# Unread matrix products in TensorE's gaps, and a last group finished four quarters a step, in a one-core ConvNeXt-like block

### What does this kernel compute?

```python
x = x + _L0_conv_ref(_ln_c(x), Wf, bf, Wv, bv, Wp, bp, sim_alpha, sim_beta)
t = _to_tokens(x)
t = t + _L0_ffn_ref(_ln_t(t), W1, b1, W2, b2)
x = _from_tokens(t, x)

# attention, in each 28x28 quarter of an image and each head
sim = sigmoid(sim_beta + sim_alpha * einsum('bmc,bnc->bmn', cen_n, tok_n))
mask = one_hot(argmax(sim, axis=1))
sim = sim * mask
agg = (einsum('bmn,bnc->bmc', sim, v2) + vc) / (sim.sum(-1, keepdims=True) + 1.0)
out = einsum('bmn,bmc->bnc', sim, agg)

# feed-forward, for each of 5 groups of 6 images (images 30 and 31 get zeros)
gamma = max(abs(h_group)); h = clip(h_group * 128 / (gamma + 1e-5), -128 + 1e-5, 128 - 1e-5)
h = gelu(h)
gamma = max(abs(y_group)); out = clip(y_group * 128 / (gamma + 1e-5), -128 + 1e-5, 128 - 1e-5)
```

### Which lines change?

Three edits. In the tail's steps `fill(2)` puts two products of 128x256 f32, whose result nobody reads (bank 6 of PSUM, unused in the tail), ahead of `project` and again ahead of `x_back(0)`. In the last slot of each of the five groups, `end_of_group` puts four such products behind `center_products`. And the last group's 24 quarters are clipped and finished four a step in the tail's steps 0 to 5, where it was three in each of 8 steps; the stores of the last images' halves move in SyncE's order behind the finished halves 1, 5, 9 and 11 (before: 2, 5, 8 and 11).

```diff
-            steps = [s[:3] for s in steps if left_out is None or left_out not in s]
+            steps = [s[:3] for s in steps if (left_out is None or left_out not in s) and (part == "last" or FILL not in s)]
...
+        def in_tail(place):
+            return range(4 * place, 4 * place + 4) if place < GQ // 4 else ()
...
-                if h % 3 == 2:
-                    done(sp, "t_done", GROUPS * GQ + (2 * (h // 3) + 1))
-                    store(GROUPS * GSIZE, h // 3)
+                if h % 4 == 1:
+                    done(sp, "t_done", GROUPS * GQ + (h // 4 * 2 + 1))
+                    store(GROUPS * GSIZE, h // 4)
+            done(sp, "t_done", GROUPS * GQ + BODY - 1)
+            store(GROUPS * GSIZE, XB - 1)
...
-                    for d in range(3 * place, 3 * place + 3) if part == "last" else (place,):
+                    for d in in_tail(place) if part == "last" else (place,):
...
-                    for d in range(3 * place, 3 * place + 3):
+                    for d in in_tail(place):
...
+            def unread(n):
+                for _ in range(n):
+                    mm(bank(6, 128, 256), ident, cst[:, 0:256], start=True, stop=True)
+
+            def fill(n):
+                def step(k, q, place, use):
+                    unread(n)
+                return step
+
+            def end_of_group(g):
+                def step(k, q, place, use):
+                    if q == g * GQ + GQ - 1 + X:
+                        reached(pe, h_max, (g + 1) * (GQ * 2 * FC) - 1)
+                        unread(4)
+                return step
...
-                        (R, 1, t_back(1), FFN), (A, 1, aggregate), (R, 1, hidden_tiles(0, 2), FFN), (A, 1, project),
+                        (R, 1, t_back(1), FFN), (A, 1, aggregate), (R, 1, hidden_tiles(0, 2), FFN), (A, 1, fill(2), FILL), (A, 1, project),
+                        (X, 1, fill(2), FILL),
                         (X, 1, x_back(0)), (R, 1, hidden_tiles(2, 4), FFN), (X, 1, x_back(1)),
...
-                        (X, 1, centers), (A, 1, spread(1)), (M, 0, features(0, 1)), (X, 1, center_products),
+                        (X, 1, centers), (A, 1, spread(1)), (M, 0, features(0, 1)), (X, 1, center_products), (X, 1, end_of_group(g), FFN),
```

More of the change, by code:

```diff
@@ L199, in build @@
         X, M, A, R = 4, 3, 2, 0
-        FFN, FINAL = "ffn", "final"
+        FFN, FINAL, FILL = "ffn", "final", "fill"
         def pipeline(eng, g, part, steps):
             left_out = {"first": FINAL, "middle": None, "last": FFN}[part]
-            steps = [s[:3] for s in steps if left_out is None or left_out not in s]
+            steps = [s[:3] for s in steps if (left_out is None or left_out not in s) and (part == "last" or FILL not in s)]
             def slots(js, body, runs):
```

### What does the profiler show before the change?

How to read it: one execution, slowest core, us unless ns; L and a number is a source line. 1 busy time by engine, 2 the same in 40 slices (tenths; PEclk the granted TensorE clock), 3 DMA queues, 4 the chain that set the end, 5 groups by cost and what they waited for, 6 DMA issues and landing times.

```text
span 3052.9 us, 62593 instructions
## 1 busy us (share of the span) xinstructions
PE 2839.2 (93%) x20918; PEld 1957.2 (64%) x20918; DVE 2680.4 (88%) x5540; ACT 2172.5 (71%) x4510; POOL 1869.5 (61%) x4275
## 2 busy tenths in 40 slices
PE   3999999999999999999999999999999999999984
PEld 2666676556666765666666666666655766666553
DVE  3788888899999989899998999999989999998954
ACT  2677777887777779767776977677788777677941
POOL 1566666347777753677776357777734777774353
PEclk9999999999999999999999999999999999999976
DMA  1011111002222210222221012222100222220024
GB/s 44 17 38 36 33 33 33 9 17 65 65 65 65 70 44 1 65 69 74 67 64 49 1 49 65 65 64 65 57 25 17 68 74 67 71 66 25 17 72 135
DMA packets 30932, 154.29 MB, mean 51 GB/s; under 512 B 6483, under 2 KB 6804, under 8 KB 30612
## 3 DMA queue, kind: packets, MB, share of 16 engines
q1 hardware_dynamic: 30612, 150.28, 17.8%
HBM read 75.60 MB, written 74.66 MB: 49 GB/s over the span
## 4 chain that ended last, share of the span: by engine, by line
PE 49%; POOL 30%; issue 9%; DVE 9%; ACT 1%; DMA 0%; SPq 0%; POOLq 0%; DVEq 0%
PE ps L948 18%; PE ps L1025 8%; PE ps L1080 8%; POOL mo_x L379 6%; PE ps L901 5%; DVE st_x L658 5%; PE ps L920 4%; POOL mo_x L374 3%; PE ps L1008 3%; DVE cenx L667 3%; POOL n2c L394 2%; PE ps L965 1%; PE ps L931 1%; POOL ninv L425 1%; POOL nxy L417 1%
## 5 line engine op out<-in xcount | busy, mean ns | idle before, releaser
L948 PE MATMUL ps<-wfT,xn 97*112 97x384 f32 x1792 | 730.8, 516 | 0.1
L1025 PE MATMUL ps<-tok,w1T 98*128 98x392 f16 x2880 | 617.1, 338 | 6.4 <-ACT turns L577 1.6
L518 ACT ACTIVATE sq<-ps 112x384 f32<-112x384 f32 x896 | 431.9, 490 | 226.9 <-PE ps L948 224.2
L769 DVE TENSOR_REDUCE hmax<-ps 128x1 f32<-128x392 f32 x720 | 383.6, 561 | 49.2 <-PE ps L1025 28.4
L1025 PEld LDWEIGHTS ps<-tok,w1T 98*128 98x128 f16 x2880 | 275.3, 99 | 229.9 <-issue 76.0
L702 DVE TENSOR_REDUCE n<-sq 112x32 f32<-112x1536 f32 (+1 forms) x256 | 396.3, 1548 | 20.6 <-ACT sq L518 6.6
L948 PEld LDWEIGHTS ps<-wfT,xn 97*112 97x112 f32 x1792 | 284.8, 182 | 180.2 <-issue 55.7
L574 ACT ACTIVATE turns<-ps,scale 128x1176 f32<-128x1176 f32 x240 | 363.5, 1515 | 45.3 <-DVE scale L792 39.8
L463 POOL CAST turns<-turns 128x392 f16<-128x392 f32 x240 | 169.6, 707 | 353.8 <-ACT turns L574 343.8
L524 ACT ACTIVATE sig<-cosb,betac 112x896 f32<-112x896 f32 x128 | 133.4, 1042 | 317.9 <-DVE cosb L712 317.9
L487 ACT ACTIVATE xnT<-ps,mo_x 112x96 f32<-112x96 f32 x896 | 305.2, 455 | 72.5 <-POOL mo_x L381 72.5
(11 more groups left out here) (141 smaller groups left out, 6174.7 us busy)
## 6 DMA issues: line engine op xcount, KB each, us to landing
xbuf<-in_x SPq DMA_DIRECT2D x64, 588.0 KB, 4.8
out<-xbuf SPq DMA_DIRECT2D x64, 588.0 KB, 6.0
turns<-out SPq DMA_DIRECT2D x60, 588.0 KB, 6.4
out<-turns SPq DMA_DIRECT2D x60, 588.0 KB, 4.4
tok<-in_L_ffn_W SPq DMA_DIRECT2D x2, 142.5 KB
cst<-in_constants SPq DMA_DIRECT2D x1, 195.0 KB
wf<-in_L_conv_Wf SPq DMA_DIRECT2D x1, 144.0 KB
tok<-in_L_conv_Wv SPq DMA_DIRECT2D x1, 144.0 KB
```

Of the source, the lines that this page charges most:

```text
L518: nc.scalar.activation(sq[:, t, :], bank(2 + t % 2, TN, D), ACT.Square).then_inc(f_sq, 1)
L769: v.tensor_reduce(o, bank(6 + u % 2, 128, HT), AX.X, ALU.max, apply_absolute_value=True)\
L948: mm(bank(2 + t % 2, TN, D), xn[:, k % 2, t * TN:(t + 1) * TN], wfT[:, :], start=True, stop=True)\
L1025: ins = mm(dst, w1T[:, c * 128:(c + 1) * 128], tok[:, bass.ds(place, 1), part, s * HT:(s + 1) * HT].rearrange("p a n -> p (a n)"), start=p ...
```

### What were the times without the change?

| what | value |
|---|---|
| time, median of 3 runs | 3051.05 us (3048.34 to 3052.36) |
| the profiled execution | 3054.72 us, span 3052.9 us, mean granted clock 0.969 |
| busy share of PE, DVE, ACT, POOL | 93%, 88%, 71%, 61% |
| PE by the chain that ended last | 49% of the span; POOL 30%; DVE 9% |
| one step of the tail (from one L658 to the next, 2951.31 to 2975.14 us) | 23.8 us |
| L447 on POOL, 3 quarters clipped in a step of the tail | 2.94 us |
| L807 on DVE, 3 quarters finished in a step of the tail | 2.91 us |
| stores of finished halves, loads of halves to be finished | 60 and 60 of 588 KB, 4.4 and 6.4 us to landing (medians) |

### What was predicted before the run?

In two places TensorE idles about two microseconds, then works at clock 0.50 for some eleven, and that work was taken to bound. Sum: 3051 - 12 + 1 - 15 - 7 = 3018 us; predicted 3019, range 3009 to 3034.

### Did it help?

New time over old: 0.9962, so close to no change.

The changed kernel took 3037.9 us (median of 9 runs, 3034.4 to 3045.53) beside 3051.05 us for the kernel before (median of 9, 3046.88 to 3054.88): a ratio of 0.9962, 95% interval 0.9952 to 0.9971, so 12 us (0.4%) faster. It was faster as forecast, but by 12 us where 32 were forecast, and the time lies above the range of 3009 to 3034 us. Measured once more beside the kernel before it gave 0.9971 (0.9961 to 0.9981), 9 us.

What follows compares the result with a forecast made beforehand.

Steps and rivals of the forecast that it cites:

- the groups' ends: Start of each second pass: four products fill TensorE's 1.78 us gap, ScalarE waits less; 1.4 us for each of five, -7 us.
- the tail's clock: Tail steps: fills in gaps of 0.8 and 1.08 us hold TensorE's clock; 3 us in each of four steps, -12 us.
- longer clips and finishes: Tail: the extra finish and clip, and a fill at low clock in the last step, give back about 1 us.
- shorter end: After the last residual: everything finished in step 5, so the end is near that residual plus about 8 us; -15 us.
- this end without any gain of the clock: Whole kernel: only the shorter end gains, the clock does not; about 3043 us.
- The way to a slower kernel that was named: Tail: clock falls anyway, unread products add 1 to 2 us a step, VectorE waits for buffers; 3056 us; slower 0.02.

### Why was the forecast wrong: 7 us expected from the groups' ends cost 3 to 9 us instead, and the tail's clock gave 3 us for 11?

The forecast was 3019 us from 3051: 11 us from a clock kept up in the tail (12, less 1 for longer clips and finishes), 15 us from a shorter end, 7 us from a clock kept up at the ends of five groups (these add up to 3018). The kernel took 3037.9 us, 12 us less by the ratio. The three parts, each measured by a kernel with or without it:

| part | forecast | measured |
|---|---|---|
| last group finished four quarters a step | -15 | -14.6 (0.9952 of the kernel before, alone) |
| fills in the tail | -11 | -2.7 (0.9943 with both) |
| products at the groups' ends | -7 | +3.3 (1.0011, alone); +5.8 or +8.5 (0.9962 and 0.9971 with all three, for 0.9943 without them) |

The first two lines and the +3.3 were measured side by side on one chip; the +5.8 and +8.5 are differences of ratios that were not. The 95% intervals of 0.9962 and 0.9943 overlap (0.9952 to 0.9971, 0.9927 to 0.996); that the products gain nothing rests on the kernel with them alone (1.0002 to 1.0021).

**The shorter end was right in kind, and its sum came out by two errors that offset each other.** The main cause of the 12 us gained is this: with four quarters a step alone the kernel took 3029.33 us beside 3042.45. Two more rounds of store, load and finish used to follow the last image's residual; in the traces the time from that residual to the end went from 23.7 to 4.9 us. That is 18.8 us, for the 15 forecast with 8 us behind the residual, while the kernel gained 14.6; so some 4 us went elsewhere, where 1 was allowed for. Where is open, as no trace of the kernel before was taken beside that run; that the sum fits so well is partly luck. For this end without any gain of the clock the forecast named 3043 us, though its own terms give 3037; 0.9952 of 3051 us is 3036.

**The groups' ends are the step that failed first, and the larger part of the miss (10 to 16 us; the tail's clock is 8).** The forecast said: the clock holds through the gap, ScalarE waits less at the start of the second pass (which runs the GELU over the group's 48 tiles), 1.4 us a group. That start did come sooner where the products ran at full clock: the scale was ready 4.15 to 4.26 us behind `hmax`, the group's first maximum, for 5.60 in four of five groups before. What the forecast put at nothing is the rest of the pass. VectorE, not TensorE, sets its pace, and after a start at full clock its loop ran slower. These are four rows of its timeline in the kernel before and, below them, four in a long pass of the changed kernel:

```profile
2290.67 1.37 DVE L839 SCALAR_TENSOR_TENSOR turns<-turns 128x1176 f16<-128x1176 f32 x1
2292.00 0.36 DVE L832 CAST turns<-turns 128x392 f16<-128x392 f32 x1
2292.28 0.55 DVE L844 TENSOR_REDUCE ymax<-tok 96x1 f32<-96x392 f32 x1
2292.75 1.37 DVE L839 SCALAR_TENSOR_TENSOR turns<-turns 128x1176 f16<-128x1176 f32 x1
```

```profile
2292.54 1.37 DVE L844 SCALAR_TENSOR_TENSOR turns<-turns 128x1176 f16<-128x1176 f32 x1
2293.83 0.67 DVE L837 CAST turns<-turns 128x392 f16<-128x392 f32 x1
2294.42 0.54 DVE L849 TENSOR_REDUCE ymax<-tok 96x1 f32<-96x392 f32 x1
2294.89 1.36 DVE L844 SCALAR_TENSOR_TENSOR turns<-turns 128x1176 f16<-128x1176 f32 x1
```

There is no idle time in either. In the second the cast takes 0.67 us for 0.36, and from one two-input instruction to the next it is 2.35 us for 2.08; the tile before it took 2.03, so two tiles take 4.38 us for 4.16. GpSimd's timeline shows what runs beside it, in the kernel before and then in the changed one:

```profile
2292.03 0.71 POOL L463 CAST turns<-turns 128x392 f16<-128x392 f32 x1 [1.37 <-ACT turns L574]
```

```profile
2291.08 3.79 POOL L468 CAST turns<-turns 128x392 f16<-128x392 f32 x2 [0.59 <-ACT turns L579]
2295.46 3.21 POOL L468 CAST turns<-turns 128x392 f16<-128x392 f32 x1 [0.59 <-ACT turns L579]
```

Before, GpSimd's cast starts with VectorE's and is over when the two-input instruction begins. After a start at full clock it begins in the middle of that instruction (at 2295.46 us, in the one from 2294.89), is held over the next one and takes up to 3.2 us, so that it and the cast behind it run on beside VectorE's cast at 2293.83 us. Running side by side is not by itself what costs: VectorE's cast before that one (2291.80 us) lies inside GpSimd's long cast and took 0.35 us, and in the kernel before the two casts run beside each other at 0.36 and 0.71 us. Which phase of the two costs was not settled. The Trainium skill (GPSIMD Engine Reference, section "Specifications") says that the two engines share their way to SBUF and get in each other's way when VectorE's instruction has two SBUF inputs or runs in a 2-port mode; the trace agrees for the instruction with two SBUF inputs, beside which GpSimd's cast of 0.71 us became 3.2. That VectorE's own cast went from 0.36 to 0.67 us, with one input, is a measurement of these traces; whether it runs in such a mode no run here shows.

Which rhythm a pass settles in went with the clock at its start, without exception. In three traces of kernels with the products at the groups' ends (the changed one twice, and those products alone), 9 of 15 passes have the clock at 1.00 in both 5 us stretches behind the scale, and take 109.5 to 109.6 us from the scale to `ymax`, the maximum that ends the pass; the other 6 lost the clock there and take 105.0 to 105.9. In four traces without those products all 20 passes start at 0.50, and take 104.9 to 106.5. That the long passes come from GpSimd's cast, and not from the clock alone, is shown by the kernel in which GpSimd wrote zeros where it had cast, reading nothing: its two passes with the clock at 1.00 took 104.5 and 105.5 us, and the kernel took 0.9909 of the kernel before, against 0.9971 for the changed one on the same chip, 19 us less. Its write took 0.42 us everywhere, also where it began inside the two-input instruction. Whether the missing read or the shorter instruction did it is not separated, for both changed at once; and reading is not needed for VectorE's cast to be slow, as some of its casts took 0.67 us beside a write that reads nothing.

So each group's end bought 1.6 to 2.7 us where the clock was lost again (109.1 to 110.2 us for the pass from `hmax` to `ymax`, 111.8 as a mean before) and paid 1.9 to 3.5 where it stood at 1.00 behind the scale (113.7 to 115.3). Nor did the products always hold the clock: in six of the nine long passes it fell as they began and came back before the scale. They then took 3.2 to 3.7 us for 1.99, and the scale came 5.7 us behind `hmax`, no sooner than before (4.7 to 5.6); these are the passes of 115.3 us. Since a pass goes one way or the other, the time depends on how many are long: the traced execution with two took 3034.4 us, the one with four, of the second measurement, 3043.4 us. The changed kernel's nine times spread over 11 us, the nine of before over 8.

**The clock in the tail failed in a second step: the longer clip was taken to stand beside TensorE's work and the longer finish to cost part of 1 us, and both stand ahead of it.** I took 3 us in each of four steps. The features did halve where the clock held (2.38 us for 4.18), but it held over them in two of four steps only; three steps from one stats (L663) to the next took 23.4, 22.0 and 23.4 us for 23.8. Two reasons are in the change itself. VectorE's finish of four quarters (3.86 us for 2.91) stands ahead of `uT`, which TensorE's product `project` waits for, so that gap grew from 0.82 to 1.76 us with four quarters a step alone; the fill of 1.03 us in it leaves 0.9. The clip, now 3.92 us for 2.94, stands ahead of the center norms on GpSimd, and as soon as TensorE was faster it waited 1.80 us for `qT` behind it; with a clip of three quarters, in the one step of another trace whose clock held, that wait was 0.72 us and the step took 19.8. In the first of the two steps the clock also fell behind that wait (the next four feature records took 2.77 us, 1.46 in the second). With GpSimd's clips moved behind its center norms and marks (and no products at the groups' ends) that wait vanished, two steps took 19.5 and 20.1 us, the tail 127.6 us for 134.5, and the kernel 0.9913 of the kernel before for 0.9943: 9 us, of which the tails show 7. The other reason is the clock itself: it still fell in the third and fourth step of that kernel, behind the gaps of about 0.9 us that are left ahead of `project`, in spite of its fill, and those of 0.8 to 0.9 us ahead of the centers, which have no fill. Why it held in the first step and fell in the fourth with the same two gaps (0.90 and 0.93 us) was not settled. Single tails differ too: those of the changed kernel took 136.7 and 137.2 us, the one with four quarters a step and no fill 137.1, so the 2.7 us rest on the times and not on the tails' lengths.

**The way to a slower kernel that was named** (four quarters a step outrun the transfers) did not happen: VectorE's four finishes take 3.86 us in one piece in all six steps that have them. Nor did the unread products lengthen the steps whose clock fell (23.4 us for 23.8).

### What carries over to other kernels?

A clock that is kept up is worth only what the engine that sets the pace can use: look at who is without idle time in the stretch behind the gap, and price the change there, not by TensorE's halved rows. Where two engines get in each other's way, as VectorE and GpSimd did here, a changed start can move a steady loop from a harmless overlap to a costly one and keep it there for all its turns; compare the mean of one instruction in groups that the diff doesn't touch (707 became 1146 ns here). And when a stretch gets faster, list what stood beside it in the order of each other engine, since that is the next wait: here a clip and a finish of 3.9 us each in front of products that needed none of them.

### What did the runs show of the hardware that was not expected?

- The same loop of 48 tiles has two steady rhythms, 4.16 and 4.38 us for two tiles, and in all 35 passes with this loop unchanged stayed in the one it fell into; scale to `ymax` is 109.51 to 109.56 us in all nine long ones. With one more wait on GpSimd's cast, three passes changed from the short rhythm to the long one on the way.
- GpSimd's cast of 128x392 takes 0.71 us beside VectorE's cast, and up to 3.21 us when it starts inside VectorE's two-input instruction (1.37 us), which itself took no longer. A write of zeros there, with nothing read, kept its 0.42 us.
- Four unread products of 128x256 f32 (8 records) took 1.99 us at full clock and 3.2 to 3.7 us where it fell as they began, in 6 of 15 groups; there it was back before the scale. In 6 others it stayed through them and fell later, behind TensorE's next gap of 1.29 us, and in 3 it stayed throughout.
- In two of the four starts of a first pass in the changed kernel's trace the clock fell (0.62 in the first 8 us of both), and these two first passes took 2 us more (446.2 and 446.5 us for 444.2 to 444.5); the instructions there are the same in both kernels. The kernel without products at the groups' ends has one such pass too (0.62, 446.2 us).
